# Smaller input loads and longer runs of filler matmuls in an eight-core vision-tower kernel

## The chip, the cores and the metric

The kernel runs on all 8 cores of one Trainium2 chip. Each core works on two of the 16 images with its own copy of every weight. The metric is device time in microseconds of the slowest core, so one late core sets it.

## The reference, cut to what matters

```python
# tokenizer: 16 images of 3x112x112 in 49 patches of 16x16x3 = 768 values
x = patches @ W_patch + b_patch + pos_embed            # 768 -> 128
K0 = sum((x @ W_spinor + b_spinor)**2)
x_enh = ((x @ W_coord + b_coord) @ W_embed + b_embed) * K0 + x
h = layernorm(x_enh) * ln_gamma + ln_beta; h = h @ W_out + b_out
# retention: 8 heads of 16, scores times a decay, no softmax, group norm
h = h + groupnorm((Q @ K.T * decay) @ V) * gn_w + gn_b # from layernorm(h)
# mixture of experts: 2 shared and 64 routed experts, top 6 by gate
x = layernorm(h)
out = shared + sum_e (silu(x @ Wg[e]) * (x @ Wu[e]) @ Wd[e]) * gate[:, e] + x
h = h + out
```

All experts are computed for all tokens, and the gate is zero where an expert was not chosen. Everything is float32.

## The kernel before

Each core holds 98 tokens (two images of 49). The features lie on the 128 partitions and the tokens along the free dimension. Every engine has one program that is written out by hand in order, and semaphores tie them together. There is no scheduler.

**Loads.** SyncE issues the embedding input in two loads (`EMBED_LOADS = [4, 2]`, L24 and L253 to L256: four chunks of 128 rows, then two chunks with the position table and small vectors), then `mats` (L257). It then waits until the last embedding load has landed (L258) and issues the expert weights (L259 to L261) in 17 loads, sixteen of four experts and one of two (`LOADS`, L47). For each partition a load of four experts is one row of 6,144 bytes. All 66 experts have their own place in `raw_w`, so no load waits for a buffer. ScalarE issues three small loads (`mats`' first columns, `coord`, `gn`; L325 to L327).

**TensorE, first stage.** It begins with 40 filler matmuls (`keep_clock("start")`, L593): bf16 products of ones, 128x128 by 128 columns, whose result nobody reads. It then waits for the first embedding load (L594), multiplies four chunks (`embed`, L589), does six small products for biases and weight products (L600 to L606), runs eight fillers (`half`, L607), waits for the second embedding load and multiplies the last two chunks. A chain of small products follows (L613 to L705), each of which waits for ScalarE or VectorE in between: manifold, variance, queries and keys, scores, attention, group norm. In the waits stand further runs of fillers, with their counts in the table `FILL` (L60) and written by `keep_clock` (L581 to L584). They write columns 384 to 511 of a PSUM bank that is not in use there.

**TensorE, expert stage.** `gate_up` (L712) and `down` (L726) do three products for each expert, in 15 units (`UNITS`, L45) of mostly five experts. The down products of a unit come four units later (`LAG`). `product` (L707) cuts each in two halves of 64 columns: L709 and L710. A float32 product is two matmul instructions in the trace, so an expert is 12 matmuls and 12 weight loads. `gate_up` waits for a load of experts where a load begins with that expert (L715, L716).

The order of the work is only that of the code. The change touches the tables, the first loop of TensorE's program and three more places in it.

Of the kernel before, what the change touches and what calls it, by code (L numbers as in the profile page):

```python
# [20 lines left out]
DIM = 128  # L21
PDIM = CHANNELS * PATCH * PATCH
KCHUNKS = PDIM // 128
EMBED_LOADS = [4, 2]  # L24
EMBED_START = [sum(EMBED_LOADS[:i]) for i in range(len(EMBED_LOADS) + 1)]
assert EMBED_START[-1] == KCHUNKS
COORD, SPINOR = 8, 4
# [16 lines left out]
SIZES = [SHARED + FIRST_ROUTED] + [UNIT] * 11 + [3, 2, 2]  # L44
UNITS = [list(range(sum(SIZES[:n]), sum(SIZES[:n + 1]))) for n in range(len(SIZES))]  # L45
assert sum(SIZES) == ALL_EXPERTS
LOADS = [4] * 16 + [2]  # L47
LOAD_START = [sum(LOADS[:i]) for i in range(len(LOADS) + 1)]
assert LOAD_START[-1] == ALL_EXPERTS
RING = 3  # L50
# [6 lines left out]
BY_TOKEN = 2  # L57
TOKEN_BANK = GATE_BANKS[len(UNITS) % RING]

FILL = dict(start=40, half=8, spin=1, k0=7, t=2, v0=12, sd1=2, keys=4, stats=5, groups=20, att=4, norm=1)  # L60


def columns(*widths):

    ends = np.cumsum(widths)
    return [slice(int(e - w), int(e)) for e, w in zip(ends, widths)]
# [4 lines left out]
W_CT, W_MAN, W_BC, W_SPIN, W_BOUT, W_BV, W_ONES = columns(DIM, DIM, 1, SPINOR, DIM, DIM, 1)  # L71
# [10 lines left out]
def build(nc, embed_d, mats_d, gn_d, coord_d, spare_d, experts_d, out):  # L82
    with ExitStack() as ctx:
        def sb(name, shape, dt=F32):
            return ctx.enter_context(nc.sbuf_tensor(name, shape, dt))

        def sem(name):
            return ctx.enter_context(nc.semaphore(name))
# [3 lines left out]
        mats = sb("mats", [128, C_R.stop])  # L92
        gn = sb("gn", [1, 2, DIM])
        coord = sb("coord", [COORD + 1, W_ONES.stop])
# [41 lines left out]
        sd1 = sb("sd1", [DIM, IMAGES, PAD])  # L136
# [45 lines left out]
        ps = ctx.enter_context(nc.psum_tensor("ps", [128, 8, 512], F32))  # L182

        in_embed = [sem(f"in_embed{i}") for i in range(len(EMBED_LOADS))]
        in_coord, in_first, in_second, in_gn = (sem(f"in_{n}") for n in ("coord", "first", "second", "gn"))
        in_experts = [sem(f"in_experts{i}") for i in range(len(LOADS))]
        out_stored = sem("out_stored")

        p_man_w, p_cog, p_bias, p_bcen, p_x, p_spin, p_man, p_k0, p_enh, p_g, p_var0 = (
            sem(f"p_{n}") for n in ("man_w", "cog", "bias", "bcen", "x", "spin", "man", "k0", "enh", "g", "var0"))  # L190
# [29 lines left out]
        def real(padded):  # L220
            return padded[:, :, 0:SEQ]
# [30 lines left out]
        def _(sp):  # L252
            for i, loaded in enumerate(in_embed):  # L253
                end = E_CHUNK[EMBED_START[i + 1] - 1] if i < len(EMBED_LOADS) - 1 else E_SPIN
                cols = slice(E_CHUNK[EMBED_START[i]].start, end.stop)
                sp.dma_start(embed_in[:, cols], embed_d[:, cols]).then_inc(loaded, 16)  # L256
            sp.dma_start(mats[:, SECOND], mats_d[:, SECOND]).then_inc(in_second, 16)  # L257
            sp.wait_ge(in_embed[-1], 16)  # L258
            for i in range(len(LOADS)):  # L259
                es = slice(LOAD_START[i], LOAD_START[i + 1])  # L260
# [315 lines left out]
        def _(pe):  # L576
            mm = nc.tensor.matmul
# [3 lines left out]
            def keep_clock(name, bank=7):  # L581

                for _ in range(FILL[name]):
                    mm(ps[:, bank, 384:512], filler, filler, start=True, stop=True)  # L584

            def embed(k, last=None):

                chunk = embed_in[:, E_CHUNK[k]]
                ins = mm(ps[:, 0, 0:TOK], chunk[:, TOK:], chunk[:, 0:TOK], start=(k == 0), stop=(k == KCHUNKS - 1))  # L589
                if last is not None:  # L590
                    ins.then_inc(last, 1)

            keep_clock("start")  # L593
            pe.wait_ge(in_embed[0], 16)  # L594
            for k in range(EMBED_START[1]):
                embed(k)
            pe.wait_ge(in_first, 16)
            pe.wait_ge(in_coord, 16)
            both, one_row = mats[:, A_LNB].broadcast_to([DIM, 96]), coord[0:1, W_ONES]
            mm(ps[:, 6, 0:96], mats[:, A_WOUT], both, start=True, stop=False)  # L600
            mm(ps[:, 6, 0:96], coord[0:1, W_BOUT], one_row.broadcast_to([1, 96]), start=False, stop=False)  # L601
            pe.wait_ge(in_gn, 16)
            mm(ps[:, 6, 48:96], gn[:, 1, :], one_row.broadcast_to([1, 48]), start=False, stop=True)
            mm(ps[:, 6, 96:144], gn[:, 0, :], one_row.broadcast_to([1, 48]), start=True, stop=True).then_inc(p_bias, 1)
            mm(ps[:, 1, 0:DIM], coord[0:COORD, W_CT], coord[0:COORD, W_MAN], start=True, stop=True)  # L605
            mm(ps[:, 1, DIM:DIM + 1], coord[:, W_MAN], coord[:, W_BC], start=True, stop=True).then_inc(p_man_w, 1)  # L606
            keep_clock("half")  # L607
            pe.wait_ge(in_embed[1], 16)
            for k in range(EMBED_START[1], KCHUNKS):
                embed(k, p_x if k == KCHUNKS - 1 else None)  # L610

            pe.wait_ge(a_man_w, 1)
            mm(ps[0:SPINOR, 1, 0:TOK], coord[:, W_SPIN], coord[:, W_BC].broadcast_to([COORD + 1, TOK]), start=True,  # L613
               stop=False)
# [5 lines left out]
            mm(ps[0:SPINOR, 1, 0:TOK], embed_in[:, E_SPIN], xT[:], start=False, stop=True).then_inc(p_spin, 1)  # L620
            mm(ps[:, 7, 0:TOK], w_man[:, 0:DIM], xT[:], start=True, stop=True).then_inc(p_man, 1)  # L621
            mm(ps[:, 3, 0:TOK], center[:], xT[:], start=True, stop=False)
            pe.wait_ge(a_spin, 1)
            mm(ps[:, 5, 0:TOK], ones[0:SPINOR, :].broadcast_to([SPINOR, DIM]), spin_sq[:], start=True,  # L624
               stop=True).then_inc(p_k0, 1)
# [21 lines left out]
            pe.wait_ge(v_h, 1)  # L647
            pe.wait_ge(g_wq, 2)
            mm(ps[:, 1, 0:TOK], wq_one[:, 0, :], real(hid_h), start=True, stop=True).then_inc(p_q, 1)  # L649
            pe.wait_ge(a_hsq, 1)  # L650
            mm(ps[:, 6, 0:TOK], mean_all, real(h_sq), start=False, stop=True).then_inc(p_var1, 1)
            mm(ps[:, 2, 0:TOK], wq_one[:, 1, :], real(hid_h), start=True, stop=True).then_inc(p_q, 1)
# [14 lines left out]
            for t in range(TILES):  # L667
                tile = slice(t * ROW_TILE, (t + 1) * ROW_TILE)
                for i in range(IMAGES):
                    last = mm(ps[rows_of(i), score_bank(t), 0:TOK], kT[tile, i, :], q_one[tile, :, own(i)], start=True,  # L670
                              stop=True)
                last.then_inc(p_score, 1)
            pe.wait_ge(v_hscaled, 1)
            pe.wait_ge(g_hgn, 1)
            mm(ps[:, 7, 0:TOK], center[:], h_gn[:], start=True, stop=False)
            pe.wait_ge(a_own, IMAGES)
            pe.wait_ge(a_v, 1)
            for t in range(TILES):
# [15 lines left out]
               stop=True).then_inc(p_groups, 1)  # L694
# [5 lines left out]
            norm = att_norm[:].rearrange("p i s -> p (i s)")  # L700
# [115 lines left out]
```

## Time and profile before

| | us |
|---|---|
| median of 3 runs | 74.18 (73.5 to 74.85) |
| the profiled execution | 74.74 |
| its span, slowest core (core 5) | 72.7 |
| spans of the eight cores | 64.6 to 72.7 |
| TensorE busy, share of the span | 64.8 (89%) |
| DMA, mean | 14.22 MB, 196 GB/s |

The time of the profiled execution is 2.0 us more than the span of its slowest core. The profile covers one execution on all eight cores. They do the same work on different images. Times in rows count from the start of the core's own span. [...]

### The profile page before, as it was taken

The page shows a single profiled execution, that of the slowest core. Times are in us where ns is not written, and L with a number is a line of the kernel's source. Part 1 is how long each engine was busy: PE and PEld are TensorE (multiplying, and loading weights), DVE is VectorE, ACT ScalarE, POOL GpSimd, SP SyncE. Part 2 cuts the span into 40 slices and gives each one's busy share as a digit, 9 for nine tenths or more (in the row PEclk, how much of TensorE's full clock was granted, in tenths as well). Part 3 has the DMA queues.
Part 4 walks back from the last instruction along what each step waited for, and adds up shares of the span by engine and source line. Part 5 has one row for each costly group of instructions (what it writes and reads, how often), then busy time and mean ns, then how long its engine had stood idle before and what let it go on. Part 6 is the DMA issues. An engine that isn't in the chain of part 4 may idle for free.

```text
span 72.7 us, 2384 instructions; the slowest of 8 cores (64.6 to 72.7 us)
## 1 busy us (share of the span) xinstructions
PE 64.8 (89%) x1042; PEld 60.3 (83%) x1042; DVE 30.7 (42%) x91; ACT 18.0 (25%) x43; POOL 20.5 (28%) x34
## 2 busy tenths in 40 slices
PE   5980999999999999899989993997999999999970
PEld 5970999768999967798969983996999999999940
DVE  4400400110207552525659975076173376384130
ACT  0700001031102566542913330303113303322100
POOL 5800230000000300002055976052432652476300
DMA  0794129999999999999999999999200000000001
GB/s 0 161 219 151 41 54 331 220 223 294 311 294 352 320 308 304 328 342 346 337 298 359 318 320 348 321 378 392 94 0 9 0 0 14 0 0 9 0 0 28
DMA packets 3166, 14.22 MB, mean 196 GB/s; under 512 B 360, under 2 KB 843, under 8 KB 3156
## 3 DMA queue, kind: packets, MB, share of 16 engines
q1 hardware_dynamic: 2992, 13.98, 61.2%
q10 hardware_dynamic: 164, 0.09, 0.8%
q8 instruction: 8, 0.13, 0.7%
q14 instruction: 2, 0.02, 0.1%
HBM read 14.02 MB, written 0.05 MB: 194 GB/s over the span
## 4 chain that ended last, share of the span: by engine, by line
PE 82%; DMA 9%; issue 4%; DVE 2%; ACT 0%; DVEq 0%
PE ps L709 35%; PE ps L710 13%; DMA embed_in<-in_embed 9%; PE ps L584 6%; PE ps L589 4%; PE ps L759 1%; PE ps L617 1%; PE ps L682 1%; PE ps L621 1%; PE ps L627 1%; PE ps L624 1%; PE ps L601 1%; PE ps L605 1%; PE ps L649 1%; PE ps L642 1%
## 5 line engine op out<-in xcount | busy, mean ns | idle before, releaser
L710 PE MATMUL ps<-x2T,raw_w 128*64 128x98 f32 x248 | 28.8, 248 | 1.2 <-issue 1.2
L709 PE MATMUL ps<-x2T,raw_w 128*64 128x98 f32 x248 | 28.9, 248 | 0.3 <-issue 0.3
L709 PEld LDWEIGHTS ps<-x2T,raw_w 128*64 128x64 f32 x248 | 23.2, 136 | 2.7 <-issue 2.7
L710 PEld LDWEIGHTS ps<-x2T,raw_w 128*64 128x64 f32 x248 | 23.3, 136 | 0.0
L321 POOL TENSOR_TENSOR gated<-hid,spread 128x490 f32<-128x490 f32 (+2 forms) x14 | 14.4, 1032 | 15.2 <-DVE hid L549 15.1
L710 PE MATMUL ps<-gated,raw_w 128*64 128x98 f32 x124 | 18.1, 247 | 0.6 <-issue 0.6
L709 PE MATMUL ps<-gated,raw_w 128*64 128x98 f32 x124 | 18.0, 247 | 0.0
L549 DVE TENSOR_TENSOR hid<-silu,ps 128x490 f32<-128x490 f32 (+3 forms) x15 | 8.9, 597 | 12.5 <-ACT silu L399 12.5
L399 ACT ACTIVATE silu<-ps 128x490 f32<-128x490 f32 (+2 forms) x14 | 7.5, 532 | 23.9 <-PE ps L710 23.9
L710 PEld LDWEIGHTS ps<-gated,raw_w 128*64 128x64 f32 x124 | 12.9, 137 | 0.0
L709 PEld LDWEIGHTS ps<-gated,raw_w 128*64 128x64 f32 x124 | 12.9, 137 | 0.0
L584 PE MATMUL ps<-const-bfloat16-1.0 128*128 128x128 bf16 x106 | 11.7, 281 | 0.8 <-PEq L809 0.8
L560 DVE STREAM_TRANSPOSE spread<-ps 128x640 f32<-128x640 f32 (+2 forms) x15 | 11.0, 741 | 0.9 <-PE ps L759 0.9
L584 PEld LDWEIGHTS ps<-const-bfloat16-1.0 128*128 128x128 bf16 x106 | 10.2, 133 | 1.1 <-issue 0.8
L589 PE MATMUL ps<-embed_in 128*128 128x98 f32 x12 | 3.1, 435 | 2.1 <-DMA embed_in<-in_embed 2.1
L589 PEld LDWEIGHTS ps<-embed_in 128*128 128x128 f32 x12 | 2.8, 330 | 2.4 <-DMA embed_in<-in_embed 2.4
L301 POOL TENSOR_SCALAR h_gn<-h_scaled,vectors 128x98 f32<-128x98 f32 x1 | 0.6, 581 | 13.9 <-DVE h_scaled L465 13.9
L305 POOL TENSOR_TENSOR residual<-h2T,x2T 128x98 f32<-128x98 f32 x1 | 0.4, 393 | 8.8 <-DVE x2T L523 8.8
L331 ACT ACTIVATE w_man<-ps 128x129 f32<-128x129 f32 x1 | 0.3, 281 | 8.6 <-PE ps L606 8.6
L428 DVE TENSOR_REDUCE w_sum<-mats 128x1 f32<-128x128 f32 x1 | 0.3, 286 | 4.7 <-DMA mats<-in_mats 4.7
L316 POOL TENSOR_TENSOR gated<-hid,rstd 128x392 f32<-128x392 f32 x1 | 0.9, 947 | 3.4 <-DVE hid L549 3.4
L295 POOL COPY wq_one<-mats 128x64 f32<-128x64 f32 x2 | 0.4, 236 | 5.3 <-DMA mats<-in_mats 5.3
(186 smaller groups left out, 78.5 us busy)
## 6 DMA issues: line engine op xcount, KB each, us to landing
raw_w<-in_experts SPq DMA_DIRECT2D x16, 768.0 KB, 20.1
embed_in<-in_embed SPq DMA_DIRECT2D x1, 452.0 KB, 6.5
raw_w<-in_experts SPq DMA_DIRECT2D x1, 384.0 KB, 24.4
embed_in<-in_embed SPq DMA_DIRECT2D x1, 253.5 KB, 6.8
mats<-in_mats SPq DMA_DIRECT2D x1, 226.0 KB, 6.9
mats<-in_mats ACTq DMA_DIRECT2D x1, 65.0 KB, 6.7
out_t<-out_sb SPq DMA_DIRECT2D x1, 49.0 KB
coord<-in_coord ACTq DMA_DIRECT2D x1, 18.2 KB
```

The costliest lines, as they stand in the source:

```text
L316: link(nc.gpsimd.tensor_tensor(target, source, rstd2[:].unsqueeze(1).broadcast_to([128, size, TOK]), ALU.mult))
L321: nc.gpsimd.tensor_tensor(target, source, gates, ALU.mult).then_inc(g_gated, 1)
L399: nc.scalar.activation(silu[:, n % RING, unit_cols(n)], source, ACT.Silu).then_inc(a_silu, 1)
L549: nc.vector.tensor_tensor(hid[:, n % HID_RING, unit_cols(n)], silu[:, n % RING, unit_cols(n)], ps[:, UP_BANKS[n % RING], unit_cols(n)], AL ...
L560: nc.vector.transpose(spread[:, n % SPREAD_RING, 0:size * DIM], by_token.rearrange("p b e -> p e b").unsqueeze(3) .broadcast_to([128, size ...
L584: mm(ps[:, bank, 384:512], filler, filler, start=True, stop=True)
L589: ins = mm(ps[:, 0, 0:TOK], chunk[:, TOK:], chunk[:, 0:TOK], start=(k == 0), stop=(k == KCHUNKS - 1))
L601: mm(ps[:, 6, 0:96], coord[0:1, W_BOUT], one_row.broadcast_to([1, 96]), start=False, stop=False)
L605: mm(ps[:, 1, 0:DIM], coord[0:COORD, W_CT], coord[0:COORD, W_MAN], start=True, stop=True)
L617: mm(ps[:, 2, 0:DIM + 1], center[:], w_og[:], start=True, stop=True).then_inc(p_cog, 1)
L709: mm(out_ap[0:COLS], weights[:, 0:COLS], moving, start=start, stop=stop)
L710: return mm(out_ap[COLS:], weights[:, COLS:], moving, start=start, stop=stop)
```

## The change

Three things are changed. First, the embedding input comes in three loads of two chunks (the last with the tables), and TensorE waits for each: 44 fillers, pair one, 7 fillers, pair two, the six small products, 7 fillers, pair three. Second, the experts come in one load of four and 31 loads of two, whose rows are 3,072 bytes a partition; SyncE issues 32 loads in place of 17, and `gate_up` waits for a load every second expert. Third, the filler runs in the gaps are mostly longer, and three new ones stand ahead of waits (`sq`, `hsq`, `scores`). The numbers of filler matmuls go from 106 to 149 in all. Behind the embedding, eleven runs are longer or new by 34 together, and one (`k0`) has one less.

```diff
-EMBED_LOADS = [4, 2]
+EMBED_LOADS = [2, 2, 2]
...
-LOADS = [4] * 16 + [2]
+LOADS = [4] + [2] * 31
...
-FILL = dict(start=40, half=8, spin=1, k0=7, t=2, v0=12, sd1=2, keys=4, stats=5, groups=20, att=4, norm=1)
+FILL = dict(start=44, half=7, spin=5, sq=4, k0=6, t=3, v0=15, hsq=3, sd1=4, keys=5, scores=3, stats=8, groups=28, att=6,
+            norm=1)
...
             keep_clock("start")
-            pe.wait_ge(in_embed[0], 16)
-            for k in range(EMBED_START[1]):
-                embed(k)
-            pe.wait_ge(in_first, 16)
-            pe.wait_ge(in_coord, 16)
...
-            keep_clock("half")
-            pe.wait_ge(in_embed[1], 16)
-            for k in range(EMBED_START[1], KCHUNKS):
-                embed(k, p_x if k == KCHUNKS - 1 else None)
+            for part in range(len(EMBED_LOADS)):
+                pe.wait_ge(in_embed[part], 16)
+                for k in range(EMBED_START[part], EMBED_START[part + 1]):
+                    embed(k, p_x if k == KCHUNKS - 1 else None)
+                if part == 0:
+                    keep_clock("half")
+                if part == 1:
+                    pe.wait_ge(in_first, 16)
+                    pe.wait_ge(in_coord, 16)
...
+                    keep_clock("half")
...
             mm(ps[:, 3, 0:TOK], center[:], xT[:], start=True, stop=False)
+            keep_clock("sq", 4)
             pe.wait_ge(a_spin, 1)
...
             mm(ps[:, 1, 0:TOK], wq_one[:, 0, :], real(hid_h), start=True, stop=True).then_inc(p_q, 1)
+            keep_clock("hsq", 3)
             pe.wait_ge(a_hsq, 1)
...
             mm(ps[:, 7, 0:TOK], center[:], h_gn[:], start=True, stop=False)
+            keep_clock("scores", 6)
             pe.wait_ge(a_own, IMAGES)
```

On TensorE, the start of the program before (`const-bfloat16-1.0` is the filler, `embed_in` the embedding input):

```order
L584 MATMUL ps<-const-bfloat16-1.0 128x128 x40
L589 MATMUL ps<-embed_in 128x98 x4
L600 MATMUL ps<-mats 128x96
L601 MATMUL ps<-coord 128x96
L603 MATMUL ps<-coord,gn 128x48
L604 MATMUL ps<-coord,gn 128x48
L605 MATMUL ps<-coord 128x128
L606 MATMUL ps<-coord 128x1
L584 MATMUL ps<-const-bfloat16-1.0 128x128 x8
L589 MATMUL ps<-embed_in 128x98 x2
```

and the same place now:

```order
L585 MATMUL ps<-const-bfloat16-1.0 128x128 x44
L590 MATMUL ps<-embed_in 128x98 x2
L585 MATMUL ps<-const-bfloat16-1.0 128x128 x7
L590 MATMUL ps<-embed_in 128x98 x2
L605 MATMUL ps<-mats 128x96
L606 MATMUL ps<-coord 128x96
L608 MATMUL ps<-coord,gn 128x48
L609 MATMUL ps<-coord,gn 128x48
L610 MATMUL ps<-coord 128x128
L611 MATMUL ps<-coord 128x1
L585 MATMUL ps<-const-bfloat16-1.0 128x128 x7
L590 MATMUL ps<-embed_in 128x98 x2
```

The first wait is now for two chunks and not for four, and two chunks and seven fillers stand ahead of the second.

On SyncE, the whole queue of loads before:

```order
L256 DMA embed_in<-in_embed 128x904
L256 DMA embed_in<-in_embed 128x507
L257 DMA mats<-in_mats 128x452
L261 DMA raw_w<-in_experts 128x1536 x16
L261 DMA raw_w<-in_experts 128x768
```

and now:

```order
L257 DMA embed_in<-in_embed 128x452 x2
L257 DMA embed_in<-in_embed 128x507
L258 DMA mats<-in_mats 128x452
L262 DMA raw_w<-in_experts 128x1536
L262 DMA raw_w<-in_experts 128x768 x31
```

One load more stands ahead of `mats`, and 15 more in the experts. The bytes are the same.

## Rows read from the trace of the kernel before

**Rows 1.** Spans and mean granted TensorE clock, three of the cores
```profile
core 3: 71.8 us, clock 0.905
...
core 5: 72.7 us, clock 1.000
...
core 7: 66.0 us, clock 1.000
```

**Rows 2.** Timeline of TensorE, core 5: start, duration, line, operation [idle before]
```profile
0.83 4.43 PE L584 MATMUL ps<-const-bfloat16-1.0 128*128 128x128 bf16 x40 [0.83 <-PEq L809]
7.36 2.03 PE L589 MATMUL ps<-embed_in 128*128 128x98 f32 x8 [2.10 <-DMA embed_in<-in_embed]
...
12.78 1.12 PE L589 MATMUL ps<-embed_in 128*128 128x98 f32 x4
...
18.24 0.95 PE L584 MATMUL ps<-const-bfloat16-1.0 128*128 128x128 bf16 x7
...
21.88 1.49 PE L584 MATMUL ps<-const-bfloat16-1.0 128*128 128x128 bf16 x12
```

**Rows 3.** Timeline of TensorE, core 7
```profile
5.37 1.13 PE L589 MATMUL ps<-embed_in 128*128 128x98 f32 x8
...
8.33 0.64 PE L589 MATMUL ps<-embed_in 128*128 128x98 f32 x4
...
12.99 0.28 PE L584 MATMUL ps<-const-bfloat16-1.0 128*128 128x128 bf16 x2
13.10 0.41 PE L642 MATMUL ps<-enh_sq,mean_col 128*128 128x98 f32 x2
...
20.13 1.33 PE L584 MATMUL ps<-const-bfloat16-1.0 128*128 128x128 bf16 x20
21.75 0.43 PE L701 MATMUL ps<-att_norm,center_gn 128*128 128x98 f32 x2 [0.28 <-DVE att_norm L511]
```

**Rows 4.** Busy time by window, cores 5 and 7: embedding to first expert, expert stage
```profile
7.36:31.84 24.48, 24.08 (x195) 21.06 (x196) 7.55 (x35) 6.60 (x23) 1.59 (x4) 1.00 0.86 263
31.84:70.10 38.26, 36.09 (x808) 35.09 (x807) 21.14 (x43) 10.12 (x19) 16.36 (x17) 1.00 0.51 176
```
```profile
5.37:22.92 17.55, 17.12 (x196) 14.58 (x196) 7.57 (x35) 6.61 (x23) 1.59 (x4) 1.00 0.88 267
22.92:63.50 40.58, 36.37 (x808) 35.16 (x807) 21.13 (x43) 10.12 (x19) 16.34 (x17) 1.00 0.64 212
```

**Rows 5.** Timeline of TensorE, first embedding matmul of cores 0, 3 and 6
```profile
5.74 1.13 PE L589 MATMUL ps<-embed_in 128*128 128x98 f32 x8 [1.00 <-DMA embed_in<-in_embed]
```
```profile
6.73 1.13 PE L589 MATMUL ps<-embed_in 128*128 128x98 f32 x8 [1.77 <-DMA embed_in<-in_embed]
```
```profile
6.36 1.13 PE L589 MATMUL ps<-embed_in 128*128 128x98 f32 x8 [1.31 <-DMA embed_in<-in_embed]
```

**Rows 6.** Windows of cores 3 and 6; third column from the end: granted clock
```profile
8.00:21.00 13.00, 13.00 (x69) 11.28 (x69) 1.63 (x8) 1.76 (x7) 1.01 (x3) 0.50 0.84 241
```
```profile
8.20:18.20 10.00, 10.00 (x51) 8.48 (x51) 1.27 (x6) 1.40 (x5) 0.64 (x2) 0.50 0.88 235
```

**Rows 7.** Windows of core 7 (PE, PEld, DVE, ACT, POOL, clock, DMA share, GB/s)
```profile
28.75:35.58 6.83, 5.60 (x127) 5.41 (x128) 6.51 (x10) 1.74 (x3) 4.96 (x6) 1.00 1.00 336
35.58:42.60 7.02, 5.61 (x129) 5.44 (x128) 2.85 (x4) 1.16 (x2) 2.59 (x3) 1.00 1.01 324
42.60:49.72 7.12, 5.61 (x129) 5.41 (x128) 2.85 (x4) 1.16 (x2) 2.29 (x2) 1.00 0.85 292
49.72:55.09 5.37, 5.37 (x128) 5.37 (x130) 2.48 (x4) 1.16 (x2) 1.43 (x2) 1.00 0.02 5
```

**Rows 8.** The page, DMA queues and issues (core 5)
```profile
q8 instruction: 8, 0.13, 0.7%
...
embed_in<-in_embed SPq DMA_DIRECT2D x1, 452.0 KB, 6.5
...
embed_in<-in_embed SPq DMA_DIRECT2D x1, 253.5 KB, 6.8
```

More of the change, by code:

```diff
@@ L593, in _ @@
             keep_clock("start")
-            pe.wait_ge(in_embed[0], 16)
-            for k in range(EMBED_START[1]):
-                embed(k)
-            pe.wait_ge(in_first, 16)
-            pe.wait_ge(in_coord, 16)
[L599 to L606, printed above, removed]
-            keep_clock("half")
-            pe.wait_ge(in_embed[1], 16)
@@ L609, in _ @@
-            for k in range(EMBED_START[1], KCHUNKS):
-                embed(k, p_x if k == KCHUNKS - 1 else None)
+            for part in range(len(EMBED_LOADS)):
[7 more added lines that the diff above has]
+                    pe.wait_ge(in_coord, 16)
+                    both, one_row = mats[:, A_LNB].broadcast_to([DIM, 96]), coord[0:1, W_ONES]
+                    mm(ps[:, 6, 0:96], mats[:, A_WOUT], both, start=True, stop=False)
+                    mm(ps[:, 6, 0:96], coord[0:1, W_BOUT], one_row.broadcast_to([1, 96]), start=False, stop=False)
+                    pe.wait_ge(in_gn, 16)
+                    mm(ps[:, 6, 48:96], gn[:, 1, :], one_row.broadcast_to([1, 48]), start=False, stop=True)
+                    mm(ps[:, 6, 96:144], gn[:, 0, :], one_row.broadcast_to([1, 48]), start=True, stop=True).then_inc(p_bias, 1)
+                    mm(ps[:, 1, 0:DIM], coord[0:COORD, W_CT], coord[0:COORD, W_MAN], start=True, stop=True)
+                    mm(ps[:, 1, DIM:DIM + 1], coord[:, W_MAN], coord[:, W_BC], start=True, stop=True).then_inc(p_man_w, 1)
+                    keep_clock("half")
```

## The prediction

> **What bounds the kernel now.** I read the spans of all cores first, because the metric is the slowest. They differ by 8 us: core 5 took 72.7 us and core 7 took 66.0 [rows 1]. The work is the same, so the reader should look for where the slow core loses time. The timeline of TensorE shows it at the start. On both cores 40 fillers run until 5.26 [rows 2]. On core 7 the first embedding load is there by then and the embedding begins at 5.37 [rows 3]; on core 5 it begins at 7.36, after an idle time of 2.10 [rows 2].
>
> The delay of 2.0 is not the whole loss. The windows show 17.55 us from the first embedding matmul to the first expert matmul on core 7, and 24.48 on core 5, for the same 196 matmuls [rows 4]. So core 5 works at half rate: its embedding takes 2.03 for eight matmuls against 1.13 on core 7 [rows 2, 3]. Fillers tell the clock best, since they wait for nothing. Core 5 needs 1.49 for twelve and 0.95 for seven, 0.108 us each [rows 2]; core 7 needs 1.33 for twenty and 0.28 for two, 0.058 each [rows 3]. [...] The clock column says 1.00 for core 5, which its own rows contradict, but on cores 3 and 6 the column shows it: they idled 1.77 and 1.31 before the embedding [rows 5] and then had a granted clock of 0.50 for 13 and 10 us [rows 6]. Core 0 idled 1.00 [rows 5]. So in this execution 1.0 us of idle is borne there, and 1.3 is not.
>
> In the expert stage the windows show a second loss. Core 7 needs 40.58 us for it, and core 5, which begins 8.9 us later, 38.26 [rows 4]. I cut core 7's stage at the places where TensorE resumes from its pauses, which follow on no wait in the code. Each window holds 128 matmuls and 128 weight loads, 256 instructions, and lasts 6.83, 7.02 and 7.12 us while expert loads run at about 320 GB/s; once they are over (5 GB/s) the same number takes 5.37 [rows 7]. That is 1.46 + 1.65 + 1.75 = 4.9 us of pauses. The page has a queue of kind "instruction" with 8 packets and 0.13 MB, 16 KB each [rows 8]; at 64 bytes an instruction that is one packet for 256. I read the pauses as TensorE's own code arriving late behind expert data. The experts themselves are not late: the expert stage is no shorter after a late start than its pauses explain, as 40.58 - 4.9 = 35.7 on core 7, and core 5 without two pauses of 1.5 and 0.8 has 36.0.
>
> [...]
>
> **The embedding.** I work it on core 5, the latest. 44 fillers take 4 x 0.108 = 0.43 more, until 5.7. The first pair is half the bytes of a load that landed 6.5 us after its issue on core 5 [rows 8]. No row shows a load of this size at this place; bounds are the 6.5 of the full load, if only its slowest queue counts, and half of it, 3.3. I take 4.9, the middle, which is hidden by the fillers. The pair costs 0.5 to 1.0 and seven fillers 0.4 to 0.75, which brings TensorE to 6.6 to 7.4. The second pair completes the bytes that landed at 7.36. The idle time of 2.10 becomes 0 to 0.8, below the 1.0 that core 0 bore. So the clock stays up, or comes up during the fillers. From 7.4: pair two 0.5, the six products and seven fillers 1.9 (from 6.4, where core 7's eight matmuls end but for their overlap, to 8.33 [rows 3]), and pair three 0.6, whose bytes landed at 1.2 + 6.8 = 8.0. The embedding ends at 10.4, against 12.78 + 1.12 = 13.9 [rows 2]. On a core that is not late it ends later than before: four fillers 0.2 and six 0.35, together 0.55.
>
> **The fillers in the gaps.** 33 more at 0.058 cost 1.9 us at full clock if nothing hides them, and nothing if waits hide all. Before L642 there is no gap: it starts 0.11 after two fillers begin [rows 3], and three of the runs (`t`, `sd1`, `att`, 5 more fillers, 0.3) are of this kind. Before L701 idle time of 0.28 is left behind 20 fillers [rows 3], and VectorE's last step of the group norm ends it, so most of the eight there are hidden. I count `groups`, `stats`, `keys`, `scores` and `v0` (18) as hidden and half of `spin`, `sq` and `hsq` (11) as paid, 0.3 to 0.4: 0.7 in all. From the embedding's end to the first expert core 7 needs 22.92 - 8.97 = 13.95 [rows 3, 4]. On the late core the first expert matmul comes at 10.4 + 13.95 + 0.7 = 25.0, against 31.84.
>
> **The expert loads.** [...] SyncE issues 15 more loads; nothing else stands in its queue until the output. [...] Under load a block arrives about 7.0 us after the last one was entered, as one window follows the other [rows 7]. A load of four is 0.786 MB, 2.4 us at 324 GB/s. If the code waits behind two loads (4.8 of the 7.0), loads of two make it 4.6, below 5.37: no pause. If it waits behind one, 5.8: a pause of 0.45. If size plays no role, 1.6 as now. [...] Below, the bound is 0, above 5.5 (three to four of 1.6).
>
> [...] In the trace 324 to 336 GB/s are reached with 768 KB loads behind each other; no row shows it with 384 KB.
>
> **The sum.** Late core: 25.0 to the first expert, 36.0 for the expert stage without pauses, 1.0 of pauses, 2.6 from the last matmul to the end (72.7 - 70.1) = 64.6. With the 2.0 between span and time it is 66.6 us, against 74.74 of the profiled execution, which itself is 0.6 above the median of 74.18. A core that is not late comes to 22.92 + 0.55 + 0.7 + 36.0 + 1.0 + 2.6 = 63.8. So the cores should lie close together.
>
> **Rivals.**
> B: the clock is held but the pauses stay. For it: half size is no proof of half a wait. Against it: the pauses vanish with the loads. Price: 36.0 + 5.5 instead of 37.0, so 69.1 + 2.0 = 71.1.
> C: one of eight cores still falls to half clock, because its second pair lands later still. For it: three of eight fell here, and one is enough. Against it: idle time is cut into pieces, and longer fillers in the gaps give the clock more chances to return. The first expert then starts at 31.84 or some us earlier, say 30, with the pauses mostly gone: 30 + 37 + 2.6 + 2.0 = 71.6.
> D, slower: a core at half clock pays each filler 0.108. If the clock stays at half for the whole first part, 33 more are up to 3.6, less what waits hide: the first expert at 34.5. With pauses as now: 34.5 + 38.3 + 2.6 + 2.0 = 77.4. It decides if idle before the second pair is over 1.3 us and code packets aren't helped.
> E: the experts become late. Against it: on core 7 the loads are over by 49.7 [rows 7], 14 us before the end of the work. A loss of 10% in rate would make them 4 us later, which would begin to matter, and cost some 1 to 2 us.
>
> **How the numbers follow.** My forecast 0.55, B 0.20, C 0.17, D 0.04, others near no change 0.04. Forecast alone: 65.0 to 68.5. The range reaches to B and C: 65.0 to 72.0. Two per cent is about what a measurement tells from no change. Faster by more takes the forecast, B but for a little, and three quarters of C: 0.87; within 0.08; slower 0.05.
>
> **What would show it.** Right: no core has idle time over 1.0 us before an embedding matmul; fillers at 0.058 everywhere after 7 us; 256 instructions in 5.4 to 5.8 us under load; first expert at 23 to 25 us on all cores; spans within some 2 us. Wrong: a core with embedding matmuls at half rate; windows of 7 us under load (B); pauses that end on an expert load (E).

## The result and the profile after

| | before | after |
|---|---|---|
| median, us | 74.22 (73.5 to 74.85, 4 runs) | 68.26 (67.64 to 70.56, 4 runs) |
| profiled execution, us | 74.74 | 67.64 |
| its slowest core | 72.7 (core 5) | 65.7 (core 6) |

The ratio after to before is 0.920, with an interval of 0.907 to 0.933: 5.96 us less. The forecast was 66.6 in a range of 65.0 to 72.0. Medians are over all executions of a kernel, while ratios and their intervals leave out the executions in a slower state, in which one half of the chip lags or the time is over 1.5% above the fastest. In the changed kernel's execution of 70.56 us two cores have a mean granted clock of 0.975 and spans of 68.4 and 68.6; the profile below is of the one of 67.64.

Spans and mean granted clock of three cores of the changed kernel; core 1 is the shortest of the eight and core 6 the longest.
```profile
core 1: 63.4 us, clock 1.000
...
core 6: 65.7 us, clock 1.000
core 7: 65.2 us, clock 0.999
```
The eight cores lie within 2.3 us, where they lay within 8 before [rows 1].

The timeline of TensorE on core 6 of the changed kernel: start, duration, line, operation, and in brackets the idle time before it.
```profile
0.83 4.85 PE L585 MATMUL ps<-const-bfloat16-1.0 128*128 128x128 bf16 x44 [0.83 <-PEq L814]
5.48 1.12 PE L590 MATMUL ps<-embed_in 128*128 128x98 f32 x4
6.39 0.64 PE L585 MATMUL ps<-const-bfloat16-1.0 128*128 128x128 bf16 x7
6.87 0.64 PE L590 MATMUL ps<-embed_in 128*128 128x98 f32 x4
...
8.86 0.58 PE L585 MATMUL ps<-const-bfloat16-1.0 128*128 128x128 bf16 x7
9.28 0.64 PE L590 MATMUL ps<-embed_in 128*128 128x98 f32 x4
...
24.70 0.30 PE L714 MATMUL ps<-hc2T,raw_w 128*64 128x98 f32 x1
...
40.82 0.30 PE L714 MATMUL ps<-x2T,raw_w 128*64 128x98 f32 x1 [1.27 <-issue]
...
47.66 0.24 PE L715 MATMUL ps<-gated,raw_w 128*64 128x98 f32 x1 [1.24 <-issue]
```
The reader is to see two things. No embedding matmul has a bracket: each pair begins where the fillers end, with no idle time such as the 2.10 of core 5 before [rows 2]. Four matmuls need 1.12 in the first pair and 0.64 in the next two. That is the step from half rate to full rate, and it comes within the embedding: the seven fillers behind the first pair take 0.64, where seven at half rate took 0.95 [rows 2]. In the kernel before, core 5 never made that step before its late embedding, while cores 3 and 6 made it (eight matmuls in 1.13 [rows 5]) and then fell back to 0.50 [rows 6]. Below, a core that fell or stayed down is said to have lost its clock. Then two pauses are left in the expert stage, and their releaser is "issue", nothing that the profile shows. The listed durations overlap: the seven fillers at 6.39 would end at 7.03, and the pair behind them starts at 6.87. So the rate of a filler is read from a difference, as the prediction's 0.058 = (1.33 - 0.28) / 18 [rows 3] and 0.108 = (1.49 - 0.95) / 5 [rows 2].

Windows of core 6 of the changed kernel (busy time and number of instructions of PE, PEld, DVE, ACT and POOL, then granted clock, DMA share, GB/s): the two stages, then three stretches of 256 instructions.
```profile
5.48:24.70 19.22, 19.14 (x236) 17.16 (x234) 6.67 (x31) 6.59 (x23) 1.59 (x4) 1.00 0.91 273
24.70:63.25 38.55, 36.05 (x808) 35.06 (x807) 21.13 (x42) 10.10 (x19) 16.34 (x17) 1.00 0.64 213
33.95:40.82 6.87, 5.61 (x134) 5.42 (x130) 4.52 (x7) 1.16 (x2) 4.26 (x4) 1.00 1.02 332
40.82:47.66 6.84, 5.60 (x127) 5.42 (x128) 2.85 (x4) 1.16 (x2) 2.28 (x2) 1.00 0.97 322
47.66:53.03 5.37, 5.37 (x128) 5.37 (x129) 2.85 (x4) 1.16 (x2) 2.19 (x2) 1.00 0.34 118
```
The first stage fell from 24.48 on the late core to 19.22 [rows 4]. Under expert loads 256 instructions still take 6.84 to 6.87, against 6.83 to 7.12 before, and 5.37 as the loads run out [rows 7].

The page of the changed kernel, DMA queues and issues (KB of one, median us from issue to landing).
```profile
q8 instruction: 8, 0.13, 0.8%
...
raw_w<-in_experts SPq DMA_DIRECT2D x31, 384.0 KB, 14.9
...
embed_in<-in_embed SPq DMA_DIRECT2D x2, 226.0 KB, 3.3
embed_in<-in_embed SPq DMA_DIRECT2D x1, 253.5 KB, 5.5
```
An expert load takes 14.9 from issue to landing. At 327 GB/s, between the 332 and 322 of the two loaded windows, its own 0.39 MB are 1.2 us. So I estimate that most of the 14.9 is time behind the loads issued before it, and that some 4.9 MB are on their way.

### The profile page after: what moved, and what is told of

Its sections match the earlier page's. It is cut to its first block, busy times and chain, and to the rows that moved or that the text cites. A ratio compares the mean times of both kernels' runs of the same rounds, so it can differ in the third digit from the quotient of the medians.

```text
span 65.7 us, 2490 instructions; the slowest of 8 cores (63.4 to 65.7 us)
## 1 busy us (share of the span) xinstructions
PE 60.0 (91%) x1085; PEld 56.9 (87%) x1085; DVE 30.7 (47%) x91; ACT 18.0 (27%) x43; POOL 20.5 (31%) x34
## 3 DMA queue, kind: packets, MB, share of 16 engines
q1 hardware_dynamic: 5296, 13.98, 68.6%
## 4 chain that ended last, share of the span: by engine, by line
PE 91%; issue 4%; DVE 1%
PE ps L714 43%; PE ps L585 17%; PE ps L715 10%; PE ps L590 3%; PE ps L764 2%; PE ps L687 1%; PE ps L635 1%; PE ps L619 1%; PE ps L630 1%; PE ps L690 1%; PE ps L679 1%; PE ps L623 1%; PE ps L627 1%; PE ps L606 1%; PE ps L674 1%
## 5 line engine op out<-in xcount | busy, mean ns | idle before, releaser
L585 PE MATMUL ps<-const-bfloat16-1.0 128*128 128x128 bf16 x149 | 13.5, 248 | 0.8 <-PEq L814 0.8
L585 PEld LDWEIGHTS ps<-const-bfloat16-1.0 128*128 128x128 bf16 x149 | 11.9, 116 | 1.1 <-issue 0.8
L590 PE MATMUL ps<-embed_in 128*128 128x98 f32 x12 | 2.4, 332 | 0.0
L590 PEld LDWEIGHTS ps<-embed_in 128*128 128x128 f32 x12 | 2.0, 239 | 0.0
## 6 DMA issues: line engine op xcount, KB each, us to landing
raw_w<-in_experts SPq DMA_DIRECT2D x31, 384.0 KB, 14.9
```

## The experiments

After the first results the theories were these. A: the load size shortens the wait for code. B: it does not. And for the first part of the kernel: the gain is the clock that no core loses, which the longer start and the split embedding bring, or which the longer gap fillers bring. Each run is compared with the kernel before on the same chip; ratios of different groups stand on different chips.

**Expert loads of four again, all else as changed.**
```diff
-LOADS = [4] + [2] * 31
+LOADS = [4] * 16 + [2]
```


> The changed kernel with the expert loads of before (16 of four and one of two). Theory A, size counts (as predicted): each block of 256 instructions again takes about 7.0 us under load, the pauses grow by 1 to 2 us and the time is 69 to 70 us. Theory B, size does not count and the pauses are fewer only because the block boundaries lie at other places: the pauses stand at the same instructions (matmuls 597, 724, 852) and last as long, time 68.3 +- 0.5.

Measured: 68.35 us (68.2 to 68.73), ratio 0.933 (0.927 to 0.940), beside 0.920 (0.907 to 0.933) of the changed kernel. Windows of core 6 of this kernel, columns as above:
```profile
33.59:40.99 7.40, 5.85 (x133) 5.47 (x129) 4.47 (x7) 1.16 (x2) 4.20 (x4) 1.00 0.99 330
40.99:48.29 7.30, 5.61 (x129) 5.44 (x129) 2.85 (x4) 1.16 (x2) 2.28 (x2) 1.00 1.00 336
48.29:53.65 5.36, 5.36 (x128) 5.36 (x129) 2.85 (x4) 1.16 (x2) 2.22 (x2) 1.00 0.20 76
```
Halving the loads takes some 0.5 us off a window on this core, where the prediction had the pause gone or down to 0.45. Pauses per core are 1.4 to 3.7 us against 1.3 to 3.3, and their mean over the eight cores is some 2.7 in both. So B holds: the size of the loads is worth nothing that these two times can show.

**The split embedding alone.** Chunks in three loads, 44 fillers and twice 7; gap fillers and expert loads as before.
```diff
-FILL = dict(start=44, half=7, spin=5, sq=4, k0=6, ..., groups=28, att=6,
+FILL = dict(start=44, half=7, spin=1, sq=0, k0=7, ..., groups=20, att=4, norm=1)
-LOADS = [4] + [2] * 31
+LOADS = [4] * 16 + [2]
```


> The kernel before with only the embedding in three loads, 44 fillers ahead and 7 behind each of the first two pairs. Theory A, the embedding's loads alone hold the clock: no core at half rate before its first expert matmul, which comes at 23 to 24.5 us; time 69 to 70 us, as the block boundaries move back and one more pause falls under load. Theory B, the longer runs in the gaps are needed as well: one or two cores fall to half rate in the first part or in the group norm; time 71 to 73 us.

Measured: 69.7 us (68.76 to 69.97), ratio 0.944 (0.919 to 0.968). By the ratios that is some 70% of the gain, with a wide interval. First experts come at 22.6 to 24.8, but in 9 of 32 spans (four executions on eight cores) the mean granted clock is below 0.99, where the changed kernel and the one with loads of four have 2 of 32 each. The clock column can miss a slow core, as it does for core 5 of the kernel before (1.000, with fillers at 0.108), so such counts are lower bounds. Pauses are 2.1 to 6.0 us per core. A new one comes early in the expert stage; here it is on core 6, in TensorE's timeline:
```profile
29.50 0.33 PE L714 MATMUL ps<-x2T,raw_w 128*64 128x98 f32 x2 [1.81 <-issue]
```

**The gap fillers alone.** The kernel before with the longer runs and the three new ones, whose calls in the code are left out here.
```diff
-FILL = dict(start=40, half=8, spin=1, k0=7, ..., groups=20, att=4, norm=1)
+FILL = dict(start=40, half=8, spin=5, sq=4, k0=6, ..., scores=3, stats=8, groups=28, att=6, norm=1)
```


> The kernel before with only the longer and new filler runs in the gaps. Theory A: a late core still idles 1.3 to 2.1 us before its first embedding load and falls to half rate, but comes back earlier by one of the longer runs: first expert on the worst core at 28 to 31 us, time 72 to 74 us. Theory B, the gap runs do most of the work: time below 70 us.

Measured: 74.99 us (73.28 to 76.23), no interval for the ratio; the kernel before took 73.61 beside it. Core 6, timeline of TensorE:
```profile
6.12 2.02 PE L589 MATMUL ps<-embed_in 128*128 128x98 f32 x8 [0.87 <-DMA embed_in<-in_embed]
...
21.55 1.81 PE L584 MATMUL ps<-const-bfloat16-1.0 128*128 128x128 bf16 x15
...
32.19 0.30 PE L712 MATMUL ps<-hc2T,raw_w 128*64 128x98 f32 x1
```
The clock is lost as before, here behind an idle time of only 0.87, and the fillers do not bring it back: at 21.55 they still cost 0.12 each. Cores with a lost clock reach the first expert at 32.0 to 32.6, against 31.84 before [rows 4]. The cores that kept it have spans of 65.3 to 66.6, the others 72.1 to 74.2. So the gap fillers recover nothing by themselves, and on a core at half rate they are a cost.

**The start 20 fillers shorter, all else as changed.**
```diff
-FILL = dict(start=44, half=7, ...
+FILL = dict(start=24, half=7, ...
```


> The changed kernel with 24 fillers at the start in place of 44, so that TensorE idles from 3.4 us until the first pair lands (3.8 to 4.9). Theory A, activity at the start brings the clock up: fillers are at half rate throughout, cores fall or stay at half rate into the first part, first expert at 25 to 29 us on the worst core, time 70 to 74 us. Theory B, the split loads alone suffice, and the length of the first run is free: embedding begins up to 1 us earlier and the time is 67.5 to 68.3 us.

Measured: 74.18 us (73.13 to 75.39), ratio 1.004 (0.997 to 1.011). The whole gain is gone. Core 2, timeline of TensorE:
```profile
0.83 2.72 PE L585 MATMUL ps<-const-bfloat16-1.0 128*128 128x128 bf16 x24 [0.83 <-PEq L814]
4.68 1.17 PE L590 MATMUL ps<-embed_in 128*128 128x98 f32 x4 [1.12 <-DMA embed_in<-in_embed]
5.64 0.95 PE L585 MATMUL ps<-const-bfloat16-1.0 128*128 128x128 bf16 x7
...
20.80 1.81 PE L585 MATMUL ps<-const-bfloat16-1.0 128*128 128x128 bf16 x15
```
The embedding begins earlier than on core 6 of the changed kernel, at 4.68 instead of 5.48, but after an idle time of 1.12, and the core is at half rate (15 fillers in 1.81) until past 20 us. Seven of the eight cores run at half rate for 10 us and more. Beginning 0.8 us sooner costs 6 in the end.

The idle time alone does not explain it. Core 5 of the same execution was idle for only 0.24 and lost its clock too:
```profile
3.80 1.18 PE L590 MATMUL ps<-embed_in 128*128 128x98 f32 x4 [0.24 <-DMA embed_in<-in_embed]
...
18.70 0.53 PE L585 MATMUL ps<-const-bfloat16-1.0 128*128 128x128 bf16 x3
```
Core 7, idle for 0.33, kept it. Behind 44 fillers, core 4 of the kernel with six loads in flight (below) was idle for 0.61 and kept it as well. So this run changes two things at once, the idle time and the number of fillers ahead of it, and it does not part them.

**The kernel before with 58 fillers at the start.**
```diff
-FILL = dict(start=40, ...
+FILL = dict(start=58, ...
```


> The kernel before with 58 fillers at the start in place of 40 and nothing else, so that no core idles long before its first embedding load of four chunks. Theory A, the idle time ahead of the embedding is the cause of the half rate: all cores at full rate from 7 us on, first expert at 23.5 to 25 us on the worst core, time 69 to 70.5 us without any split of the loads. Theory B, the split of the loads is needed: late cores still fall, time 72 to 74 us.

Measured: 70.19 us (69.61 to 71.53), ratio 0.948 (0.940 to 0.955). One number brings two thirds of the gain. The first expert comes at 23.1 to 26.0. Cores still lose their clock on the way, where the gaps behind the embedding have the short fillers: the mean clock is below 0.99 on 11 of 32 spans. Core 2 of the profiled execution, timeline of TensorE:
```profile
12.92 0.95 PE L584 MATMUL ps<-const-bfloat16-1.0 128*128 128x128 bf16 x7
```

**The same with the longer gap fillers too.** Only the split of the embedding and of the expert loads is missing.
```diff
-FILL = dict(start=40, half=8, spin=1, k0=7, ..., groups=20, att=4, norm=1)
+FILL = dict(start=58, half=8, spin=5, sq=4, k0=6, ..., scores=3, stats=8, groups=28, att=6, norm=1)
```


> The kernel before with 58 fillers at the start and the longer runs in the gaps, but with the loads of before (four chunks and two; experts by four). It differs from the changed kernel with expert loads of four (68.35 us) only by the split of the embedding. Theory A, the split gains what it takes out of the start: 58 fillers begin the embedding at 5.6 to 6.8 us against 4.6 to 5.5, so 69 to 69.7 us. Theory B, the split is of no use once the fillers are long enough: 68.3 us.

Measured: 69.79 us (69.57 to 69.98), ratio 0.957 (0.949 to 0.965), by its median 0.4 from the run above. The clock is below 0.99 on 2 of 32 spans. Core 2, timeline of TensorE:
```profile
0.83 6.21 PE L584 MATMUL ps<-const-bfloat16-1.0 128*128 128x128 bf16 x58 [0.83 <-PEq L812]
6.88 1.08 PE L589 MATMUL ps<-embed_in 128*128 128x98 f32 x8
```
Here the whole first load must be there before anything begins, at 6.2 to 6.9, where the split embedding begins at 4.6 to 5.5. Against the first experiment's kernel at 68.35, which has the same gap fillers and the same expert loads, the split is worth 1.4 us by the medians and 1.8 by the ratios; the two ran on different chips. With the short gap fillers it shows nothing: the ratios are 0.944 with the split and 0.948 with 58 fillers and no split.

**One-column gap fillers.** The 34 added ones as one column on 32x32 of the array: the same number of instructions, hardly any work. `usual` holds the numbers of before (of `k0`, the 6 of now).
```diff
-                    mm(ps[:, bank, 384:512], filler, filler, start=True, stop=True)
+                    if i < usual.get(name, FILL[name]):
+                        mm(ps[:, bank, 384:512], filler, filler, start=True, stop=True)
+                    else:
+                        mm(ps[0:32, bank, 384:385], filler[:, 0:32], filler[:, 0:1], start=True, stop=True)
```


> The changed kernel, but the 33 fillers added in the gaps have 32x32 weights and one column: as many instructions as before at the same places, hardly any work in them. Theory A, the gap fillers help by their number, since they move the boundaries of the code blocks: no pause at matmul 342, time 68 us or up to 0.8 below the changed kernel, as they cost less. Theory B, they help by their activity, which holds the clock through the attention: some cores drop to half rate at 19 to 23 us as in the kernel before, time 69 to 70 us.

Measured: 69.86 us (68.59 to 72.05), no interval. The first expert comes no sooner, 24.3 to 25.8. Even on core 0, whose fillers keep the full rate, it comes 15.47 behind the embedding's end, against 14.78 in the changed kernel: these fillers are not cheaper in time. Core 7, timeline:
```profile
21.48 2.26 PE L588 MATMUL ps<-const-bfloat16-1.0 128*128 128x128 bf16 x20
```
20 full fillers in 2.26 are 0.113 each: this core was at half rate there. On 8 of 32 spans the clock is below 0.99, as with the short gap fillers (9, and 11 with 58 at the start), against 2 with the full ones. The early pause of the split embedding alone (29.50 above) is absent, though. So the gap fillers have two effects by these counts: with their work the clock holds on all but 2 of 32 spans, and with their number the places of the pauses move.

**A limit on the expert loads in flight.** SyncE waits for an older load before it issues the next. With this the theory of the code wait is tried from the other side: if it is what the loads have in flight, a limit must end it; if it is something else, the pauses stay. The numbers are two, three and six loads of 384 KB:
```diff
             for i in range(len(LOADS)):
+                if i >= N:
+                    sp.wait_ge(in_experts[i - N], 16)
```


> The changed kernel, but SyncE waits until load i-2 of the experts has landed before it issues load i. Theory A, a block of code waits behind the expert bytes that are queued: the windows of 256 instructions shrink from 7.0 to 5.4 to 6 us and the pauses of 1.3 to 3.3 us a core go; but two loads in flight may not hold the rate (below 300 GB/s), and then experts come late instead. Time 66 to 70 us. Theory B, the delay is that of a busy memory and not of a queue: pauses as long as the loads run, windows of 7.0 us.

> As the last, with three loads in flight. Theory A: pauses shorter than in the changed kernel, longer than with two in flight; rate near 320 GB/s; time 66 to 67.5 us. Theory B: windows of 7.0 us and 68.3 us.

> As the last, with six loads in flight (2.4 MB, 7 us of transfer). Theory A, the wait is for a bounded stretch of the queue of some 4.6 us: the pauses are as in the changed kernel, 68.3 us. If the pauses go here too, it is the number of loads held back that counts and not the bytes in flight.

Measured: two, 84.37 us (ratio 1.139, 1.129 to 1.150); three, 73.97 (72.98 to 74.94, no interval); six, 68.16 (ratio 0.927, 0.922 to 0.932). One execution with six took 78.15, with the clock at 0.77 to 0.9 on one half of the chip. The window from 20 to 45 us with two (core 1) and with six in flight (core 6):
```profile
20.00:45.00 25.00, 21.27 (x425) 19.59 (x419) 13.35 (x38) 8.43 (x21) 7.59 (x8) 1.00 0.70 197
```
```profile
20.00:45.00 25.00, 24.49 (x522) 23.55 (x517) 15.38 (x39) 8.37 (x22) 9.81 (x10) 1.00 1.01 331
```
Core 7 with three in flight, the list of waits (total, number, longest):
```profile
PE ps L716 <- DMA raw_w<-in_experts: 6.3, 6, 2.1
```
With three, the pauses of 1.2 and more that had no releaser are gone, and TensorE waits for experts in their place, at 228 GB/s. With six there is no limit left to be seen: 331 GB/s, and pauses of 0.8 to 3.8 us. That is what theory A of that run expected; its reason, a wait for a bounded stretch of the queue, no trace shows. The point must lie between three and six.

**Four in flight.** The edit is the one above with N = 4.

> The changed kernel with four expert loads in flight (1.57 MB). With three the pauses at matmuls 597 and 724 were gone but experts came late, and with six all was as without a limit. Theory A, the code waits for what is in flight, so four leave a shorter pause (0 to 0.8 us each) and hold 300 GB/s: 66.5 to 68 us. Theory B, the pauses go only when the rate falls: either pauses as in the changed kernel with 68.3 us, or late experts with 69 to 71 us.

Measured: **66.07 us** (65.8 to 67.17), ratio 0.906 (0.892 to 0.921), spans of 62.3 to 63.8. Windows of core 6 of this kernel: three stretches of 256 instructions, the expert stage, and 20 to 45 us.
```profile
34.11:39.50 5.39, 5.39 (x133) 5.39 (x130) 4.24 (x7) 1.16 (x2) 3.55 (x4) 1.00 0.95 276
39.50:44.85 5.35, 5.35 (x133) 5.35 (x130) 3.08 (x5) 1.16 (x2) 2.59 (x3) 1.00 0.95 276
44.85:50.25 5.40, 5.40 (x134) 5.40 (x132) 2.85 (x4) 1.16 (x2) 2.64 (x3) 1.00 0.99 292
24.82:60.80 35.98, 35.81 (x808) 35.03 (x807) 21.14 (x42) 10.12 (x19) 16.39 (x17) 1.00 0.80 241
20.00:45.00 25.00, 25.00 (x538) 24.27 (x539) 15.67 (x41) 9.17 (x22) 9.69 (x10) 1.00 0.97 287
```
The same block now takes 5.35 to 5.40 while loads run at 276 to 292 GB/s, where it took 6.84 to 6.87 at 322 to 332. TensorE is busy for all 25.00 us of the last row. The expert stage is 35.98, against 38.55. Of the other cores, 5 and 7 each have one block of 5.8 to 6.0 left, and core 4, the slowest, waits 0.9 us for experts, so this limit is near both edges. On its page a load now takes 5.8 from issue to landing:
```profile
raw_w<-in_experts SPq DMA_DIRECT2D x31, 384.0 KB, 5.8
```
By the medians this kernel is 2.2 us below the changed one. The two ran on different chips and the intervals of their ratios overlap. But its slowest execution, 67.17, is below the fastest of the changed kernel, 67.64, and below all with loads of four (68.2 and more) and with six in flight (67.9 and more).

**The same bytes in flight as two loads of four.**
```diff
-LOADS = [4] + [2] * 31
+LOADS = [4] * 16 + [2]
...
+                if i >= 2:
+                    sp.wait_ge(in_experts[i - 2], 16)
```


> The changed kernel with expert loads of four again, two of them in flight: the same 1.57 MB in flight as with four loads of two, which took 66.07 us. Theory A, only the bytes in flight count: pauses gone and 66 to 66.5 us, so the size of the loads is free. Theory B, the size counts once the loads are limited, because one of two landing leaves half of the bytes to cover the time of a new issue: the rate falls below 280 GB/s, experts come late, and the time is 68 to 72 us.

Measured: 72.16 us (71.98 to 73.31), ratio 0.978 (0.965 to 0.991). Core 3, the window from 20 to 45 us:
```profile
20.00:45.00 25.00, 23.28 (x476) 22.21 (x471) 15.07 (x39) 8.36 (x21) 9.11 (x10) 1.00 0.76 232
```
and its list of waits:
```profile
PE ps L716 <- DMA raw_w<-in_experts: 7.1, 8, 1.5
```
The experts are late at 232 GB/s. So without a limit the size of the loads is free, and under a limit it is not: 1.57 MB in flight give 287 GB/s as four loads and 232 as two. The loads of two of this change earn nothing in it, but they allow a limit of this size. Three loads of four in flight, as many bytes as six of two, were not run.

## Why the prediction came out as it did

**The embedding: as worked out.** The first pair was there before the 44 fillers ended; the loads of two chunks took 3.2 to 4.2 in the median on the eight cores, below the 4.9 that was taken. The embedding ended at 8.5 to 9.9 on all cores, where 10.4 was worked out for a late one. That late case did not come: the prediction has a second pair that lands at 7.36, and the latest second pair here began at 6.87, so how the change bears a load as late as that was not tried. That the clock was the matter, and not the 2 us of delay, is shown by the start of 24: the embedding begins earlier, the clock is lost, and the whole gain with it. "Idle time is cut into pieces" (from rival C, the argument against it) proved to be the smaller part: 58 fillers at the start bring two thirds of the gain without any split.

**The gap fillers: the term 0.7, on core 1 measured as 0.8.** Its last pair, from the timeline, and its expert stage, from the windows:
```profile
8.39 0.64 PE L590 MATMUL ps<-embed_in 128*128 128x98 f32 x4
...
23.81:60.85 37.04, 36.04 (x808) 35.07 (x807) 21.14 (x43) 10.13 (x19) 16.35 (x17) 1.00 0.69 222
```
From the embedding's end at 9.03 to the first expert at 23.81 it is 14.78, against the 13.95 of before. The sum to the first expert, 25.0, was 24.70 on core 6. But the prediction's sum priced them as a cost only. The runs show that without them, or with them as one column, the clock is lost on 9, 11 and 8 of 32 spans instead of 2. Without them, an early block boundary also brings one pause more on six of eight cores. The split embedding alone took 69.7 with both of these; how its 1.4 us over the changed kernel divide between them was not measured.

**The pauses: the step that failed.** The sum has 1.0 us of pauses: 0.25 for each of about four, a value that the author took between no pause and 0.45. No run shows this term; in its place the runs showed 1.3 to 3.3 us a core. By the windows of core 6 two blocks are (6.87 - 5.37) + (6.84 - 5.37) = 3.0 us too long; 38.55 - 3.0 leaves 35.6, beside the 36.0 that was used. So this term was 2.0 too low and the stage without pauses 0.4 too high. The end of the sum, 2.5 and 1.9 instead of 2.6 and 2.0, gives back 0.2, and the first expert 0.3: 66.6 + 2.0 - 0.4 - 0.2 - 0.3 = 67.7, the 67.64 of the profiled execution. The prediction had put three answers beside each other, behind two loads, behind one, or "if size plays no role 1.6 as now". The third is what the loads of four showed: the size plays no role. That 68.26 still lies in the narrow range of 65.0 to 68.5 owes something to luck: the reason given for short pauses, a wait for code that shrinks with the size of a load, failed, and the pauses stayed below the 5.5 of rival B because fewer blocks were hit. Rival B was right in its mechanism; its price of 5.5 us of pauses was too high, as 1.3 to 3.3 came. Before, 2 to 4 blocks of a core have a pause of over 0.5, and now 2 have on every core. Why fewer blocks are hit is not settled; that their place moves with the number of instructions is shown by the fillers of one column. The traces show it too: matmuls counted from the start, the pauses stand at 342, 469, 597 and 725 before and at 597, 724 and 852 now, though 43 fillers more stand ahead of the experts.

The prediction read the pauses as TensorE's own code arriving late behind expert data. The times of single DMA packets in the traces show the first half of it, code that arrives late. In the kernel before, the changed one and the one with loads of four there are 59 pauses of over 0.5 us in the expert stages of the eight cores, and each ends 1.1 to 1.6 us after a packet of 16 KB of the instruction queue has landed. In all 35 cases where one core has a second pause behind a first, they are 127 or 128 matmuls apart, with the weight loads a block of some 256 instructions, and exactly one packet of 16,384 bytes lands between them: 64 bytes an instruction. Core 6 of the changed kernel enters a block at 40.82. Its next code packet starts at 45.43, takes 0.93, and TensorE resumes at 47.66. So of the 6.84 us of this block 4.6 lie ahead of the packet, 0.9 is the packet and 1.3 come behind it. With loads of four the same block has 5.0 ahead of its packet, so half the size took 0.4 off and not half. With four loads in flight core 6 has 1.3 to 1.9 ahead of it, and the packet takes 0.9 to 1.6, so it is no faster. The limit thus shortens the time before the packet starts and not its transfer. This speaks for waiting in line and against a slow memory, but it is argued and not shown. What the packet waits for in that time, and when it was asked for, the traces do not show. With six in flight the packets start as late as without a limit, by up to 4.8 us, though a load is then 7.5 from issue to landing instead of 14.9: the wait does not grow with all that is queued.

On core 6 with four loads in flight, at 276 to 292 GB/s, a block takes 5.35 to 5.40, as much as the 5.37 with the loads running out; at 322 to 332 GB/s it takes 6.84 to 6.87. Halving the loads shortened the wait a little at most: 6.8 to 6.9 against 7.3 to 7.4 per block on core 6, and nothing in the time of the kernel. In the rate the smaller loads cost nothing without a limit, 322 to 332 GB/s against 330 to 336, and with the same bytes in flight they were the faster, 287 against 232. Nor did waiting every second expert cost anything that shows: core 6 of the changed kernel has 5.37 for 256 instructions with it (47.66 to 53.03), as core 7 had before with a wait every fourth [rows 7].

**The rivals.** C did not come in the profiled execution. The 70.56 us with two cores at 0.975 may be a mild form of it, but no trace of that execution was kept. The reason given for it, that "longer fillers in the gaps give the clock more chances to return", is not borne out: with the gap fillers alone no fallen core came back before 23 us, while core 6 of the kernel before was back at 18.29, with the short ones. D's price, long filler runs at half rate, was paid with the gap fillers alone and with 24 at the start. E, late experts, came only under a limit, of two or three loads of two or of two loads of four, and with four loads for 0.9 us on one core.

**One reading was too narrow.** "1.0 us of idle is borne, and 1.3 is not" held in that one execution. With the gap fillers alone 0.87 was not borne on core 6, and with 24 fillers at the start not even 0.24 on core 5. In the profiled execution of the changed kernel, no core was idle before its embedding, and none lost its clock.

## What to carry to other kernels

Where TensorE waits for its first data in its first microseconds, cover the whole wait with fillers, generously: 18 of them more are 1 to 2 us at the worst (0.058 to 0.108 each) and saved 3.6 here, and 20 fewer cost 6. A finer split of the first load paid 1.4 more here, once the gap fillers were long too. When an engine pauses on nothing the profile shows and the pauses lie one block of instructions apart (here 127 or 128 matmuls) under heavy loads (322 to 332 GB/s), don't load faster than the work needs: find by trial the number of loads in flight between the wait for code and the wait for data (here four of 384 KB), and try smaller loads with it, so that the limit can be finer. Read the clock from rows of like instructions (a filler 0.108 or 0.058 here), not from the clock column alone.

## What the runs showed of the chip

- Behind 40 fillers, idle times of 0.87 and 1.31 before the embedding were followed by half rate for 10 to 17 us of unbroken work, and 1.00 on another core was not. Behind 24 fillers 0.24 and 1.12 were followed by it, and 0.33 was not.
- The granted clock can read 1.00 on a core whose own matmuls run at half rate (core 5 before, core 6 with the gap fillers alone, core 2 with 24 at the start).
- Fillers of one column in the gaps neither held the clock (20 full ones at 0.113 behind them) nor saved time (15.47 from the embedding's end to the first expert at full rate, against 14.78).
- 384 KB loads reach 322 to 332 GB/s behind each other, the rate of 768 KB loads (330 to 336). With two, three, four and six of them in flight it is 197, 228, 287 and 331 GB/s, each on one core.
- A block of 256 instructions of TensorE costs 5.37 us of work here. The wait that adds some 1.5 to 2 us to it under full load was there at 322 GB/s and nearly gone at 287.
- A code packet of 16 KB takes some 0.9 us, and TensorE goes on 1.1 to 1.6 us after it has landed. What made blocks late is that the packet started 4.4 to 4.6 us after the block before it was entered (core 6 of the changed kernel), instead of 1.3 to 1.9 with four loads in flight.
